# A group's experts one group later, between the next two state-space loops, with gates ahead of the down products

### What is the reference?

```python
x = x + xattn(ctx_1024, layernorm(x))      # align each of 32 sequences (64 tokens) with 256 context rows
x = x + mamba2(layernorm(x), W_in, ...)    # 32 heads, state 64, inner width 2048
x = x + moe(layernorm(x), ...)

def moe(x):                                # width 256, 8 experts of hidden width 128, 2 of them used, one shared
    scores = sigmoid(x @ gate_W) * route_scale
    top, idx = top_k(scores, 2)
    gate = sum over the two of (top / top.sum(-1)) at idx      # (token, 8), zeros elsewhere
    h = gelu(x @ W1[e] + b1[e])                                # for every e
    y = h @ W2[e] + b2[e]
    return sum_e gate[:, e] * y[e] + gelu(x @ Ws1 + bs1) @ Ws2 + bs2
```

### What was edited?

The loop over groups is unrolled in the program text. The experts of group g-1 now run after the loop of group g; the preparation of group g+1 (and the expansion of group g+2) goes into the same stretch, and experts of the last group follow at the end, by themselves. The gate is spread over the partitions by a product, multiplies the hidden values on VectorE, and all nine down products and the biases are summed in two banks; VectorE adds them to X once. Both halves of an expert's weights now come through the ring of three buffers, and none stays in the chip's memory.

```diff
-        w_e = sb("w_e", [P, E + 1, 2, D], F32R)
-        e_tile = buf("e_tile", [P, ER, 2, D], F32R)
+        e_tile = buf("e_tile", [P, ER, 2, 2, D], F32R)
-        order = [0, SHARE] + list(range(1, E))
+        order = [SHARE] + list(range(E))
...
-                def expert_halves(g, first=False):
-                    for n in range(E + 1):
-                        if n >= ER or not first:
-                            sp.wait_ge(sm["f_mm"], g * (E + 1) + n - ER + 1)
-                        sp.dma_start(e_tile[:, n % ER].bitcast(F32), e_lower[order[n]]).then_inc(expert_in[n % ER], 16)
+                def expert(g, n):
+                    i = g * EN + n
+                    if i >= ER:
+                        sp.wait_ge(sm["f_mm"], i - ER + 1)
+                    sp.dma_start(e_tile[:, n % ER].bitcast(F32),
+                                 e_pair[order[n]].rearrange("u p a d -> p u a d")).then_inc(expert_in[n % ER], 16)
...
-                    hidden(0)
-                    hidden(1)
-                    keep_warm(pe, 6)
-                    for n in range(E + 1):
-                        down(n)
-                        if n + 2 < E + 1:
-                            hidden(n + 2)
-                        ...
+                def spread_gate(g, n):
+                    pe.wait_ge(sm["h_done"], g * E + n)
+                    pe.matmul((p_x, p_z)[n % 2][:, :], lhsT=sel[:, order[n], :], rhs=gT[:, :], start=True,
+                              stop=True).then_inc(sm["gb_mm"], 1)
+
+                def down(g, n):
+                    for t in range(GT):
+                        o = (p_y0, p_y1)[t // 2][:, half(t)]
+                        if t % 2 == 0:
+                            pe.wait_ge(sm["h_low"], (g * EN + n) * 2 + t // 2 + 1)
+                        x = [part[:, n % 2, P * t:P * t + P] for part in (hh_up, hh_low)]
+                        w = [e_tile[:, n % ER, u, 1, :] for u in range(2)]
+                        pe.matmul(o, lhsT=x[0], rhs=w[0], start=False, stop=False, skip_group_check=True)
+                        pe.matmul(o, lhsT=x[0], rhs=w[1], start=False, stop=False, skip_group_check=True)
+                        mm = pe.matmul(o, lhsT=x[1], rhs=w[0], start=False, stop=(n == E), skip_group_check=True)
+                    mm.then_inc(sm["f_mm"], 1)
...
+                for g in range(NG):
+                    nxt, past, a = g + 1, g - 1, g + 2
+                    for k in range(CT + 2):
+                        ...
+                    if past >= 0:
+                        hidden(past, 0)
+                        gate_transpose(past, p_z, lambda: pe.wait_ge(sm["zs_done"], g * CT + CT))
+                    if nxt < NG:
+                        bc_project(nxt)
+                    if past >= 0:
+                        hidden(past, 1)
+                        biases(past)
+                        spread_gate(past, 1)
+                        for n in range(2, EN):
+                            hidden(past, n)
+                            down(past, n - 2)
+                            spread_gate(past, n)
+                            if a < NG and n == 4:
+                                spread(a, (p_t, p_s))
+                            if a < NG and n == 6:
+                                expand(a, (p_t, p_s), masks[0])
+                        pe.wait_ge(sm["x_up"], g + 1)
+                        ln_transpose("ln2", g, (p_o0, p_o1))
+                        down(past, E - 1)
+                        down(past, E)
...
+                def gated(g, n):
+                    v.wait_ge(sm["gb_mm"], g * E + n)
+                    v.tensor_tensor(th[:, n % 2], th[:, n % 2], (p_x, p_z)[n % 2][:, :], ALU.mult).then_inc(sm["hg_done"], 1)
+
+                def add_experts(g):
+                    v.wait_ge(sm["f_mm"], g * EN + EN)
+                    for t in range(GT):
+                        ins = v.tensor_tensor(xtile(g, t), xtile(g, t), (p_y0, p_y1)[t // 2][:, half(t)], ALU.add)
+                    ins.then_inc(sm["f_acc"], 1)
```

More of the change, by code:

```diff
@@ L788, in perceiver, with half @@
         expert_in = [sem(f"expert_in{k}") for k in range(ER)]
-        assert (E + 1) % ER == 0 and CT % LR == 0
+        EN = E + 1
+        assert EN % ER == 0 and CT % LR == 0
         AL = "p (q t) -> p q t"
         SHARE = E
-        order = [0, SHARE] + list(range(1, E))
-        PER_F = GT * (E + 1)
+        order = [SHARE] + list(range(E))
         x_ch = lambda c: INNER + P * c
         z_ch = lambda c: P * c
[L800 to L819, removed]
+        def half(t):
+            return slice(D * (t % 2), D * (t % 2) + D)
         with nc.Block() as block:
@@ L864, in _, with context @@
[L864 to L868, removed]
+                def context(a):
+                    for k in range(GT):
+                        if a:
+                            sp.wait_ge(sm["expanded"], (a - 1) * GT + k + 1)
+                        sp.dma_start(cr[:, k], ctx_tiles[:, (a * GT + k) * PAIR:(a * GT + k + 1) * PAIR]).then_inc(ctx_in[k], 16)
@@ new lines, in finished @@
+                def finished(g):
+                    sp.wait_ge(sm["f_acc"], g + 1)
+                    sp.dma_start(out_rows[:, g * GT:g * GT + GT, :], X[:, g * GT:g * GT + GT, :]).then_inc(sm["out_done"], 16)
+                context(0)
+                for c in range(LR):
+                    lower_half(0, c)
+                context(1)
+                for g in range(NG):
+                    if g + 2 < NG:
+                        context(g + 2)
+                    if g >= 1:
+                        for n in range(ER):
+                            expert(g - 1, n)
+                    for c in range(LR, LR + 2):
+                        lower_half(g, c)
+                    if g >= 2:
+                        finished(g - 2)
+                    for c in range(LR + 2, CT):
+                        lower_half(g, c)
+                    if g < NG - 1:
+                        for c in range(LR):
+                            lower_half(g + 1, c)
+                    if g >= 1:
+                        for n in range(ER, EN):
+                            expert(g - 1, n)
@@ L869, in _ @@
+                for n in range(EN):
+                    expert(NG - 1, n)
+                finished(NG - 2)
                 finished(NG - 1)
@@ L934, in prepare, with score @@
                     mm.then_inc(sm["bc_proj"], 1)
-                    yield
+                def score(g):
+                    for b in range(GB):
+                        if b == 0:
+                            pe.wait_ge(sm["bc_ready"], g + 1)
+                            pe.wait_ge(sm["dt_neg"], g + 1)
+                            pe.wait_ge(sm["x_added"], min(g + 2, NG))
+                            carrier(pe, p_t)
+                        mm = pe.matmul(p_t[T * (b % 2):T * (b % 2) + T, T * (b // 2):T * (b // 2) + T],
+                                       lhsT=BC[:, 0, b, :], rhs=BC[:, 1, b, :], start=True, stop=True)
+                    mm.then_inc(sm["g_mm"], 1)
                 def output(g, c):
                     pe.wait_ge(sm["yg_done"], g * CT + c + 1)
+                    if c == 0 and g:
+                        pe.wait_ge(sm["ln2_xt_a"], g)
+                        pe.wait_ge(sm["ln2_xt_v"], g)
                     for t in range(GT):
-                        mm = pe.matmul((p_o0, p_o1)[t // 2][:, D * (t % 2):D * (t % 2) + D],
+                        mm = pe.matmul((p_o0, p_o1)[t // 2][:, half(t)],
                                        lhsT=yg[:, c % 2, P * t:P * t + P], rhs=w_out[:, c, :],
@@ new lines, in segments @@
+                def segments(g, c):
+                    i = g * CT + c
+                    pe.wait_ge(sm["r_done"], i + 1)
+                    if i:
+                        pe.wait_ge(sm["e_done"], i)
+                    if c == 0:
+                        pe.wait_ge(sm["bc_conv"], g + 1)
+                        pe.wait_ge(sm["x_added"], min(g + 2, NG))
+                    for part in range(2):
+                        mm = pe.matmul(p_s[:, :], lhsT=later[:, :],
+                                       rhs=steps[:, c % 2, GT * part:GT * part + GT].rearrange("p q h t -> p (q h t)"),
+                                       start=(part == 0), stop=(part == 1))
+                    mm.then_inc(sm["seg"], 1)
@@ new lines, in turn, with mix @@
+                def turn(g, c):
+                    i = g * CT + c
+                    pe.wait_ge(sm["xc_done"], i + 1)
+                    if i:
+                        pe.wait_ge(sm["xd_done"], i)
+                    if c == 0:
+                        pe.wait_ge(sm["g_ready"], g + 1)
+                    for t in range(GT):
+                        mm = pe.transpose(p_t[:, P * t:P * t + P], xc[:, c % RING, P * t:P * t + P], ident[:, :])
+                    mm.then_inc(sm["x_t"], 1)
+                def mix(g, c):
+                    i = g * CT + c
+                    pe.wait_ge(sm["xd_done"], i + 1)
```

(255 more changed lines are left out.)

821 lines of the change are left out of this document (363 added, 458 removed).

### What does the profiler show before the change?

The page is one execution under the profiler, slowest core; times in us unless marked ns, Lnnn a source line. Parts: engine busy times, 40 slices in busy tenths (PEclk is TensorE's granted clock), DMA queues, the critical chain, the costliest instruction groups (busy, mean ns, idle before and its releaser), DMA issues.

```text
span 968.6 us, 16698 instructions
## 1 busy us (share of the span) xinstructions
PE 734.4 (76%) x5582; PEld 589.0 (61%) x5582; DVE 727.8 (75%) x1692; ACT 350.1 (36%) x634; POOL 473.7 (49%) x395
## 2 busy tenths in 40 slices
PE   4990000000799999997999989889998987999897
PEld 3770000000577887786888768668886776888676
DVE  5555999999669887739888755898884669888634
ACT  3662111000044444334444414444441354444223
POOL 3003324000027998215799812459993135999513
PEclk9996555555989999879999988999998799999989
DMA  5549857100621111014111201321110011111002
GB/s 182 182 146 226 222 128 244 55 14 0 230 75 45 45 44 67 1 34 151 45 45 45 67 3 34 120 66 45 45 59 22 23 44 55 45 45 67 1 23 66
DMA packets 79459, 73.92 MB, mean 76 GB/s; under 512 B 23177, under 2 KB 62098, under 8 KB 79250
## 3 DMA queue, kind: packets, MB, share of 16 engines
q1 hardware_dynamic: 62018, 57.21, 19.7%
q10 hardware_dynamic: 17360, 15.63, 5.2%
HBM read 58.48 MB, written 13.11 MB: 74 GB/s over the span
## 4 chain that ended last, share of the span: by engine, by line
PE 54%; issue 8%; DVE 8%; POOL 2%; DMA 1%; ACT 1%; SPq 0%; DVEq 0%; POOLq 0%; ACTq 0%
PE bank L941 12%; PE bank L889 8%; PE bank L890 8%; PE bank L891 8%; PE bank L995 4%; PE bank L967 3%; PE bank L980 2%; DVE d_acc L1366 2%; PE bank L204 2%; PE bank L1073 1%; DVE X L1472 1%; PE bank L914 1%; PE bank L1078 1%; PE bank L1075 1%; PE bank L1074 1%
## 5 line engine op out<-in xcount | busy, mean ns | idle before, releaser
L1366 DVE SCALAR_TENSOR_TENSOR d_acc<-bank,cw,d_acc 128x504 f32<-128x504 f32 (+2 forms) x192 | 140.9, 734 | 57.8 <-ACT d_acc L1135 53.1
L204 PE MATMUL bank<-w_in,later 128*128 128x512 f32 x178 | 49.0, 420 | 167.1 <-DVE junk L581 167.1
L204 PEld LDWEIGHTS bank<-w_in,later 128*128 128x128 f32 x178 | 34.7, 200 | 176.9 <-issue 169.3
L1254 POOL TENSOR_TENSOR d_hh_low<-d_th,d_hh_up 128x256 fp32r<-128x256 f32 x72 | 52.0, 744 | 182.8 <-ACT d_th L1190 182.8
L1207 POOL TENSOR_TENSOR d_steps<-d_da_s,tri 128x1024 fp32r<-128x1024 f32 x64 | 126.3, 1976 | 29.1 <-DVE d_da_s L1338 29.1
L941 PE MATMUL bank<-w_out,d_yg 128*128 128x256 f32 x512 | 131.7, 403 | 2.3 <-POOL d_yg L1227 2.3
L889 PE MATMUL bank<-d_XT,w_in 128*128 128x512 f32 x264 | 119.2, 451 | 11.4 <-DVE d_acc L1366 11.2
L1218 POOL TENSOR_TENSOR d_M<-d_decay,d_G 128x512 f32<-128x512 f32 x64 | 97.0, 1516 | 33.9 <-DVE d_G L1411 18.7
L941 PEld LDWEIGHTS bank<-w_out,d_yg 128*128 128x128 f32 x512 | 95.6, 196 | 20.4 <-POOL d_yg L1227 3.5
L890 PE MATMUL bank<-d_XT_low,w_in 128*128 128x512 f32 x264 | 107.9, 409 | 0.0
L891 PE MATMUL bank<-d_XT,d_w_tile 128*128 128x512 f32 x256 | 103.0, 402 | 0.0
(11 more groups left out here) (209 smaller groups left out, 1687.0 us busy)
## 6 DMA issues: line engine op xcount, KB each, us to landing
cr<-in_ctx_dram SPq DMA_DIRECT2D x32, 512.0 KB, 4.7
d_w_tile<-w_low SPq DMA_DIRECT2D x64, 256.0 KB, 2.6
d_e_tile<-e_lower SPq DMA_DIRECT2D x36, 256.0 KB, 2.6
cr<-in_L_attn_W_in_dram ACTq DMA_DIRECT2D x16, 256.0 KB, 5.6
w_low<-cr ACTq DMA_DIRECT2D x16, 256.0 KB, 5.1
e_upper<-cr ACTq DMA_DIRECT2D x9, 256.0 KB, 2.1
e_lower<-cr ACTq DMA_DIRECT2D x9, 256.0 KB, 2.6
w_e<-e_upper SPq DMA_DIRECT2D x1, 2304.0 KB, 12.0
```

Of the source, the lines that this page charges most:

```text
L204: pe.matmul(p_y1[:, :], lhsT=later[:, :], rhs=w_in[:, 0, 0:512], start=True, stop=True)
L1366: ins = v.scalar_tensor_tensor(a, p_x[:, :].rearrange(AL, t=T)[:, :, 0:T - back], cw[:, c, k:k + 1], a, ALU.mult, ALU.add)
```

### What were the times without the change?

| | |
|---|---|
| median of 3 runs | 971.12 us (970.04 to 973.68) |
| span of the profiled execution | 968.6 us |
| TensorE matmul busy | 734.4 us (76%) |
| VectorE busy | 727.8 us (75%) |
| GpSimd busy | 473.7 us (49%) |
| ScalarE busy | 350.1 us (36%) |
| share of TensorE in the chain that ended last | 54% |

### Faster or slower?

Slower: a run takes 10.7% more time than it did.

The changed kernel takes 1075.03 us (1072.43 to 1079.24) against 972.4 us for the kernel before on the same chip: ratio 1.1066, 95% interval 1.1021 to 1.111. It is slower by about a tenth; 975 to 1050 us had been predicted.

The account below looks back on a forecast made before the run. The prediction took TensorE, waiting for expert weight loads in the ring of three buffers, to decide the time. Its terms, 971 - 43 + 8 + 79 + 3 = 1018, led to a forecast of 1015 us, between 975 and 1050.

Parts of the forecast that it names:

- exposed loads of expert weights: Expert stages, ring of three buffers: from the fourth expert on TensorE waits out each load, near 4.2 us with release and issue.
- Price of one expert: Expert stages between and after the loops: 8.5 us an expert, six times, 51 us; about 3.3 us before.
- the wait lowers the clock: TensorE in the expert stages: idling half the time it hardly keeps the clock; products take about 5 us instead of 2.8.
- gates ahead of the down products: Expert stages: rival B of the experiments, the gate's chain, 2.8 us after its product, paces the experts; no chance given.
- the terms around the experts: Start, stretches between loops and end: -43, +8, +79 and +3 us, added to 971 us.
- outside the change's reach: State-space loops: TensorE sets the pace, busy 94.14 of 97 us; the change acts between loops, so no term for them.
- preparing two groups at the start: Prologue before loop 0: preparing two groups costs 3 us.
- stretch after loop 0: Between loops 0 and 1: emptied of experts, estimated at 30 instead of 73 us, a gain of 43 us.
- stretches after loops 1 and 2: Between loops 1 and 2 and loops 2 and 3: 77 us with 51 us of exposed experts, +8 us together.
- after loop 3: End of the kernel: experts of groups 2 and 3 take 74 + 68 us for 62.6 us before, +79 us.
- expected gain: Between loops: layer norm, gates and mixing preparation overlap with experts, 36 vector additions a group drop, stretch 0 gives 43 us.

### Why the direction was right and the time wrong

- **Main cause: exposed loads of expert weights. Right, and shown.** The prediction said that with the hidden product of expert n ahead of the down product of expert n-2, only the gate product lies between the release of a buffer in a ring of three and its next use. In the changed kernel TensorE waited 72.9 us for these loads, and an expert took 8.73 us. With a fourth buffer, and the order of the products as it was, the waits fell to 1.0 us, an expert to 3.47 us and the kernel from 1075.03 to 975.74 us. With three buffers and the old order of the two products it took 994.65 us.
- **Price of one expert: right.** 8.5 us were taken, 8.73 measured in the last stage. It has three parts. The load lands in 3.6 us (3.9 had been worked out). It had doubled from 256 to 512 KB, which costs 1.0 us: with half the bytes the kernel took 1051.67 us. And the wait lowers the clock, as the prediction said: with the waits of the last stage filled by products that nothing reads, its granted clock was 0.96 and an expert took 6.78 us. The 8.5 us lay between the sums for a full and a low clock (4.2 us of load with 2.8 or 5 us of products; the cited matmul durations alone don't give these two). In the trace 3.7 us pass from a release to the first product, and two experts in a row spend 5.4 and 4.3 us in their products, the second one in part at the full clock. The Trainium skill ("TensorE: Matmul & The Clock Gate", section "Wait — 56ns, not 53.3ns?") gives 426.7 ns between starts of 512-column products at 1.2 GHz and 215.7 at 2.4 GHz; the trace agrees at the low clock, with 0.43 us, and has 0.23 us at the full one, about 7% above the page.
- **The rival, gates ahead of the down products: not the cause of this loss.** The gate's chain (a product, then VectorE, ScalarE and GpSimd) could have paced the experts. Without the gate product and its multiplication the kernel took 1076.02 us; in the changed kernel the chain ends before the load does. With the loads hidden by the old order the gate product waits, 27.2 us in all, so the gates are not free there.
- **What failed: the terms around the experts.** The forecast of 1015 us (975 to 1050) added four terms, stretch by stretch, and took the loops as outside the change's reach. The sum came to +47 us, the spans differ by +107.3: all four terms were too low, by 60 us together. The measured values run from one loop's first output product to the next one's, so they hold the loops too, which grew by 15.0 us in sum where nothing had been put.

| term | predicted | measured |
|---|---|---|
| preparing two groups at the start | +3 | +9.4 |
| stretch after loop 0 | -43 | -23.4 |
| stretches after loops 1 and 2 | +8 | +27.5 |
| after loop 3 | +79 | +93.8 |

- The start was put at 3 us more. In the chain of waits the second group's expansion alone takes 4.4 us there; the rest of the 9.4 us was not followed up.
- The stretch after loop 0 was put at 30 instead of 73 us because it has no experts. From last to first output product it fell from 84.0 to 53.9 us, by 30.1, and loop 0 gave 6.7 of that back, since part of the next group's layer norm and step sizes moved into it. What is left of the stretch is a chain from engine to engine with nothing to fill it, and the expansion of group 2 was put into it. Pieces of the chain of waits there, start and duration:

```profile
406.69 1.51 PE bank L956 x8
...
408.73 1.67 DVE X L1591 x4
...
417.74 0.73 DVE d_bc_acc L1517
...
419.62 4.56 PE bank L203 x10
424.18 4.04 PE bank L901 x32
428.25 1.42 DVE X L1477 x4
...
433.72 1.94 PE bank L910 x8
```

  Sum of squares, update of X, step sizes, convolution of B and C, then ten products that keep TensorE busy (0.46 us each, the low clock), the expansion, and a second layer norm follow one another.
- The stretches after loops 1 and 2 were put at 77 us, 22 up to the first exposed load and 55 from there. In the chain of waits that load is issued at 572.28 and 759.70, 27 and 25 us after the stretches begin (at 545 and 735 us), and the next loop's convolution goes on at 637.14 and 826.47, another 65 and 67 us later: about 92 us each, at granted clocks of 0.81 and 0.77. The preparation between the experts did not all fit into the waits: after loop 1, the expansion of a later group, its addition to X and the layer norm's sums stand in the chain from 607.65 to 614.6, 7 us that are no wait for a load. From last to first output product the two grew from 81.6 and 83.6 to 95.4 and 92.0 us.
- After loop 3, group 2's experts were put at 74 us and group 3's at 68; they took 80.0 and 72.9 us, and the loop itself 3.0 us more.
- **Where the expected gain went.** The overlap works: with a fourth buffer the three steps from loop to loop are 39.3 us shorter in sum than before, though the loops in them grew by 14.9 us. But the experts were only moved. The experts of group 2, which ran between loops 2 and 3, now follow loop 3, so 34.4 us more stand after it, and preparing two groups ahead costs 10.6 us at the start. With the loads hidden in this way the kernel takes 975.74 us, 0.5% more than before. This account is read from the traces; no run puts the stage back.

### What carries over to other kernels?

In a ring of buffers count what lies between the instruction that releases a buffer and the one that needs its next content, in the consumer's own order: exchanging two products, with the ring untouched, turned a hidden load into 3.3 us of waiting per pass, and the lower clock behind the waits added almost 2 us more. One more buffer gave back 99 us and the old order 80; taking the gates off TensorE and VectorE gave nothing while the wait stood. Moving a stage later fills the gaps between loops, but it adds a stage at the end and a preparation at the start: with four groups and four buffers the 39 us gained and the 45 us added nearly cancel.

### What did the runs show of the hardware?

The clock falls with short waits that come back: within the last stage of the changed kernel single experts show a granted clock of 0.62 to 0.79. The 512-column products behind a wait of 3.3 us start 0.43 us apart; with four buffers, without such waits, they start 0.23 us apart. With half the bytes the waits were 2.3 us on average and 2.8 at most, and the granted clock in the last stage (992 to 1036) was still only 0.73. Products that nothing reads, put into the wait, shortened the kernel by 13.5 us although they were added work for TensorE, whose products follow the wait.

A load of 256 KB landed in 2.6 us and one of 512 KB in 3.6. If the time grows evenly with the size, about 1.6 us of it do not depend on the size, an estimate from these two sizes. The Trainium skill ("DMA: Bandwidth & Descriptors", section "Anatomy of one DMA — SWDGE (gpsimd) path") has the same form for DMAs issued from GpSimd, about 2.0 us plus the bytes at 436 GB/s, an estimate of 2.6 and 3.2 us here; the first agrees, for the second the measured 3.6 us decides.
